# Residual adds moved between Pool and VectorE, and the order of norms and of one slab, in a transformer block

**Profile.** How to read it: one execution, slowest core, us unless ns; L and a number is a source line. 1 busy time by engine, 2 the same in 40 slices (tenths; PEclk the granted TensorE clock), 3 DMA queues, 4 the chain that set the end, 5 groups by cost and what they waited for, 6 DMA issues and landing times.

```text
span 2783.7 us, 42261 instructions; the slowest of 8 cores (2760.2 to 2783.7 us)
## 1 busy us (share of the span) xinstructions
PE 2635.4 (95%) x12528; PEld 1158.7 (42%) x12528; DVE 1632.5 (59%) x2162; ACT 1262.6 (45%) x2063; POOL 677.9 (24%) x539
## 2 busy tenths in 40 slices
PE   4999999999998999989989999998999989999998
PEld 1444444344443444434434444443444434444444
DVE  5667425756667667642467673275666767767413
ACT  3334334456676233433533533444667752353333
POOL 0153162100000115325232351440000010235123
PEclk9999999999999999999999999999999999999999
DMA  6795221201001168652286842231000104675223
GB/s 177 224 274 176 90 91 61 46 16 31 16 1 46 46 200 265 212 171 91 76 270 215 256 152 76 76 74 33 16 16 16 23 25 135 198 257 188 85 91 107
DMA packets 58070, 321.75 MB, mean 116 GB/s; under 512 B 6528, under 2 KB 6656, under 8 KB 25088
## 3 DMA queue, kind: packets, MB, share of 16 engines
q1 hardware_dynamic: 43648, 281.29, 30.9%
q0 software_dynamic: 14208, 37.75, 6.0%
HBM read 251.92 MB, written 83.89 MB: 121 GB/s over the span
## 4 chain that ended last, share of the span: by engine, by line
PE 79%; DVE 10%; issue 5%; DMA 3%; ACT 2%; POOL 1%; DVEq 0%; SPq 0%; ACTq 0%; POOLq 0%
PE ps L548 29%; PE ps L574 24%; PE ps L637 7%; PE ps L680 4%; PE ps L694 4%; PE ps L633 4%; DVE wb L1032 2%; PE ps L604 2%; DMA xn<-wall 2%; DVE tA L1256 1%; PE ps L472 1%; PE ps L710 1%; PE ps L495 1%; PE ps L461 1%; DVE wb L1062 1%
## 5 line engine op out<-in xcount | busy, mean ns | idle before, releaser
L548 PE MATMUL ps<-xn,wb 128*128 128x512 bf16 x4096 | 928.3, 383 | 28.4 <-DVE wb L1032 17.5
L574 PE MATMUL ps<-arena,wb 128*128 128x512 bf16 x3584 | 792.3, 381 | 8.8 <-DVE R L1092 7.8
L548 PEld LDWEIGHTS ps<-xn,wb 128*128 128x128 bf16 x4096 | 402.4, 99 | 537.1 <-issue 73.9
L833 ACT ACTIVATE arena<-ps,small 128x512 bf16<-128x512 f32 x512 | 351.4, 687 | 515.4 <-PE ps L548 515.3
L1329 POOL TENSOR_TENSOR R<-R,pb 128x512 f32<-128x512 f32 x192 | 258.8, 1349 | 1167.7 <-ACT pb L853 1158.6
L574 PEld LDWEIGHTS ps<-arena,wb 128*128 128x128 bf16 x3584 | 352.0, 98 | 447.7 <-issue 35.2
L1032 DVE SCALAR_TENSOR_TENSOR wb<-ps,oddc,xn 128x512 bf16<-128x512 f32 x512 | 347.2, 743 | 179.3 <-PE ps L495 104.1
L931 ACT ACTIVATE pb<-ps,negm 128x512 bf16<-128x512 f32 (+3 forms) x640 | 372.0, 623 | 157.7 <-PE ps L680 107.3
L1073 DVE TENSOR_TENSOR arena<-arena 128x1024 bf16<-128x1024 bf16 x64 | 45.2, 706 | 438.0 <-ACT arena L833 438.0
L853 ACT ACTIVATE pb<-ps 128x512 f32<-128x512 f32 x192 | 114.7, 597 | 349.6 <-PE ps L574 349.6
L637 PE MATMUL ps<-xn,wb 128*128 128x512 bf16 x1024 | 257.2, 386 | 15.9 <-ACT arena L897 14.8
(11 more groups left out here) (101 smaller groups left out, 2114.2 us busy)
## 6 DMA issues: line engine op xcount, KB each, us to landing
xn<-wall SPq DMA_DIRECT2D x128, 1024.0 KB, 7.4
kept<-wb SPq DMA_DIRECT2D x64, 1024.0 KB, 9.9
wb<-kept SPq DMA_DIRECT2D x64, 1024.0 KB, 4.9
wb<-wall POOLq DMA_DIRECT2D x16, 1024.0 KB, 8.8
outT<-R POOLq DMA_DIRECT2D x24, 512.0 KB, 7.8
R<-xT SPq DMA_DIRECT2D x16, 512.0 KB, 13.0
R<-xT POOLq DMA_DIRECT2D x16, 512.0 KB, 10.7
outT<-R SPq DMA_DIRECT2D x16, 256.0 KB, 6.4
```

Source lines behind the costliest of these rows:

```text
L548: m = pe.matmul(ps[i][:, :], wt[:, cc * 512 + i * 128: cc * 512 + (i + 1) * 128], xsl(st, cc, t0 + nh * 512), start=(cc == 0), stop=(cc == ...
L574: m = pe.matmul(ps[b][:, :], wt[:, x % 2 * 512 + x // 2 * 128: x % 2 * 512 + x // 2 * 128 + 128], act_block(blk, x), start=(pos in (0, 1, ...
L833: act.activation(dst, ps[i][:, :], AF.Gelu, bias=b1c[:, hc:hc + 1]).then_inc(g["gelu"].sem, g["gelu"].up((f, ti, p, n, nh, i)))
```

**Timings so far.**

| | before |
|---|---|
| median of 3 runs | 2782.63 us |
| the profiled execution, its time | 2785.36 us |
| its span on the slowest core | 2783.7 us |
| spans of the 8 cores | 2760.2 to 2783.7 us |
| TensorE (PE) busy | 2635.4 us, 95% |
| VectorE (DVE) busy | 1632.5 us, 59% |
| ScalarE (ACT) busy | 1262.6 us, 45% |
| Pool busy | 677.9 us, 24% |
| granted TensorE clock, mean by core | 0.979 to 0.989 of full |
| chain of waits, by engine | PE 79%, DVE 10%, issue 5%, DMA 3%, ACT 2%, Pool 1% |

**Reference program.**

```python
def ffn(x, W1, b1, W2, b2, scale):           # D 1024, H 4096
    even, odd = x[:, 1:17][:, ::2], x[:, 1:17][:, 1::2]
    m1 = (even[:, :4, :, None] * odd[:, :4, None, :]).reshape(B, H, D)
    m2 = (even[:, 4:, :, None] * odd[:, 4:, None, :]).reshape(B, D, H)
    h = gelu(x @ W1.T + scale * bsd_bhd(x, m1) + b1)
    return h @ W2.T + scale * bsh_boh(h, m2) + b2

def attn(x):                                 # 8 heads of 128, causal
    xn = x / norm(x) * sqrt(1024) * gamma
    q, k, v = split(xn @ w_qkv.T)
    return softmax(causal(q * 128 ** -0.5 @ k.T)) @ v @ w_out.T

x = x + 0.5 * ffn(layernorm(x))              # x is 16 x 2048 x 1024
x = x + attn(layernorm(x))
x = x + 0.5 * ffn(layernorm(x))
```

**Change tried.** Product 5 joins product 1 as an add on VectorE straight from PSUM, and for p = 0 product 6 too; product 0 goes to ScalarE's eviction and Pool. VectorE adds products 5 (and 6) of pair j - 1 in the turn of pair j, behind S4 and behind the first half of a slab where one is made. The bias goes with products 0, 2, 4, 6. The fourth block's squared mean no longer waits for the third block's norm, its variance is taken after four of that norm's eight parts, and its root is taken at another projection. Head norms of heads 2 to 6 come later in the order. The next sequence's tokens and first slab come earlier.

```diff
-EVICTED = (0, 2, 3, 4, 5, 6)
+EVICTED = ((0, 2, 3, 4), (0, 2, 3, 4, 6))
+ON_DVE = ((1, 5, 6), (1, 5))
+BIASED = (0, 2, 4, 6)
...
-                self.after(1.5, ("sq", kind, h, nb))
+                self.after((4.0, 2.5, 1.5, 1.5)[nb], ("sq", kind, h, nb))
...
-                self.after(3.5, ("norm", kind, h))
+                late = 1.5 if 2 <= h < HEADS - 1 else 0
+                self.after(3.5 + late, ("norm", kind, h))
                 if kind == "k":
                     for t, what in ((5.5, "bound"), (7, "root"), (8.5, "shift")):
-                        self.after(t, (what, h))
+                        self.after(t + 2 * late, (what, h))
...
-AT_MEAN = {6: 1024, 10: 1536}
-AT_MUSQ = {6: 1024, 10: 1536}
-AT_RSTD = {7: 1024, 11: 1536}
+AT_MEAN = {5: 1024, 9: 1536}
+AT_MUSQ = {5: 1024, 9: 1536}
+AT_RSTD = {6: 1024, 13: 1536}
...
-                    if slot == 48:
+                    if slot == 46:
                         turn_tokens("f1", a[1])
-                    if slot == 53:
+                    if slot == 49:
                         even_row((a[1], "f1", 0), 0)
...
-                held["tA"] = last
-                held["rstd"] = last
+                if (st, n0) != ("at", NT):
+                    held["tA"] = last
+                    held["rstd"] = last
...
-                if a[0] == "f1" and a[2] == 0 and slot == 50:
+                if a[0] == "f1" and a[2] == 0 and slot == 47:
                     tokens("f1", a[1])
...
+                if n > 4 and what == "S1":
+                    dve.wait_ge(g["ssum"].sem, g["ssum"].at((f, ti, p, n - 1, "S4")))
...
+                if pos in (1, 5):
+                    dve.wait_ge(g["rap"].sem, g["rap"].at((f, ti, p, j, {1: 0, 5: 2}[pos])))
+                dve.wait_ge(g["m_mm"].sem, g["m_mm"].at(key))
+                b = 3 if PRODUCTS[pos][0] == 0 and j % 2 == 1 else PRODUCTS[pos][0]
+                dve.scalar_tensor_tensor(r, ps[b][:, :], 0.5, r, ALU.mult, ALU.add).then_inc(
+                    g["rad"].sem, g["rad"].up(key))
...
                             if new and j == 3 and p == 0:
                                 make(feed[8], 0)
+                            if j > 0:
+                                residual_add(f, ti, p, j - 1, 5)
+                                if p == 0:
+                                    residual_add(f, ti, p, j - 1, 6)
                             for k, c in todo[:2]:
                                 ln_one(*k, c)
-                            residual_add(f, ti, p, j, 0)
+                            if j == 3 and a and a[0] == "f1" and a[2] == 0:
+                                make_slab((a[1], "f1", 0))
...
-                            if j == 3 and a and a[0] == "f1" and a[2] == 0:
-                                make_slab((a[1], "f1", 0))
+                            if j == 3:
+                                residual_add(f, ti, p, j, 5)
+                                if p == 0:
+                                    residual_add(f, ti, p, j, 6)
...
-                ln_apply("at", seq, 1024)
-                ln_var("at", seq, 1536)
+                for cc in range(CC):
+                    ln_one("at", seq, 1024, cc)
+                    if cc == 3:
+                        ln_var("at", seq, 1536)
                 ln_apply("at", seq, 1536)
...
-                            for pos in range(2, 7):
+                            for pos in EVICTED[p]:
                                 residual_add(f, ti, p, j, pos)
```

More of the change, by code:

```diff
@@ L131, in ev_no @@
 def ev_no(f, ti, p, j, pos):
[L133 to L141, removed]
+    return EV_NO[f, ti, p, j, pos]
+EVICTED = ((0, 2, 3, 4), (0, 2, 3, 4, 6))
+ON_DVE = ((1, 5, 6), (1, 5))
+BIASED = (0, 2, 4, 6)
+EV_KEYS = [((st, seq), ti, p, j, pos) for seq in range(BPC) for st in ("f1", "f2") for ti in range(2)
+           for p in range(2) for j in range(4) for pos in EVICTED[p]]
+EV_NO = {key: n for n, key in enumerate(EV_KEYS)}
 AHEAD = 3
@@ L345, in added @@
             pos = FINAL_POS[oc % 2, (n0 // 512) % 2]
-            name = "rad" if pos == 1 else "rap"
+            name = "rad" if pos in ON_DVE[1] else "rap"
             e.wait_ge(g[name].sem, g[name].at(((st, seq), n0 // NT, 1, oc // 2, pos)))
@@ L577, in ffn @@
                                 m.then_inc(g["m_mm"].sem, g["m_mm"].up((f, ti, p, j, pos)))
-                                freed[b] = ("ev" if pos in EVICTED else "rad", (f, ti, p, j, pos))
+                                freed[b] = ("ev" if pos in EVICTED[p] else "rad", (f, ti, p, j, pos))
                                 side(st, seq, ti, p, 32 + 7 * j + pos)
@@ L838, in ffn @@
                                 b = 3 if bank == 0 and j % 2 == 1 else bank
-                                if pos not in EVICTED:
+                                if pos not in EVICTED[p]:
                                     side(st, seq, ti, p, 32 + 7 * j + pos)
@@ L843, in ffn @@
                                 if no >= NE:
-                                    key = ev_key(no - NE)
-                                    name = "rad" if key[4] < 2 else "rap"
-                                    act.wait_ge(g[name].sem, g[name].at(key))
+                                    act.wait_ge(g["rap"].sem, g["rap"].at(EV_KEYS[no - NE]))
                                 act.wait_ge(g["m_mm"].sem, g["m_mm"].at((f, ti, p, j, pos)))
                                 oc = 2 * j + OUT_OF[pos][0]
-                                if p == 1 and pos in (0, 4, 5, 6):
+                                if p == 1 and pos in BIASED:
                                     i = act.activation(evt[no % NE][:, :], ps[b][:, :], AF.Identity, scale=0.5,
@@ L883, in attn @@
                         scoring, turn = True, 0
-                        for name, pos in (("rad", 1), ("rap", 6)):
+                        for name, pos in (("rad", 5), ("rap", 6)):
                             act.wait_ge(g[name].sem, g[name].at((("f1", seq), 1, 1, 3, pos)))
@@ L1322, in residual_add @@
                 key = (f, ti, p, j, pos)
-                before = {5: 2, 4: 3}.get(pos)
-                if before is not None:
-                    pool.wait_ge(g["rap"].sem, g["rap"].at((f, ti, p, j, before)))
+                if pos == 4:
+                    pool.wait_ge(g["rap"].sem, g["rap"].at((f, ti, p, j, 3)))
                 elif p == 1:
-                    pool.wait_ge(g["rap"].sem, g["rap"].at((f, ti, 0, j, {2: 5, 3: 4, 6: 6}[pos])))
+                    name, before = {0: ("rad", 1), 2: ("rad", 5), 3: ("rap", 4), 6: ("rad", 6)}[pos]
+                    pool.wait_ge(g[name].sem, g[name].at((f, ti, 0, j, before)))
                 pool.wait_ge(g["ev"].sem, g["ev"].at(key))
```

**After the run.** The edit hardly moved the run time (-0.33%).

The kernel after takes 2776.86 us (median of 20 runs). Against runs of the kernel before on the same chips the ratio is 0.9967, with a 95% interval of 0.9953 to 0.9981: faster by 0.33%, about 9 us. The kernel before, run beside it, had a median of 2786.62 us (20 runs).

The account below looks back on a forecast made before the run. The prediction took TensorE to bound the kernel, busy 2635 of 2784 us. From 2782.6 us it took off about 31 us of waits and added 18 us of new ones, giving 2770 us, between 2754 and 2796 us.

Parts of the forecast that it names:

- The variance move: Attention's first projections: ending TensorE's wait for ScalarE's evictions, held up by the fourth block's squared mean, wins nearly all of 14.8 us.
- The bank of product 3: Feed-forwards: VectorE frees the fourth product's bank late, 2.1 us with a long sum run; 0.9 us taken at 20 places, 18 us.
- VectorE's weight sums: Feed-forwards: Pool gets fewer adds, which should shorten VectorE's sums, so 0.9 us is taken per place.
- They are elsewhere in slack: VectorE's adds outside the 20 bank places cost TensorE nothing; the VectorE time of the adds hardly changes.
- The head norms: Later head norms: waits for VectorE of 13.2 and 9.8 us; five of eight heads get more room, winning 11 of 23.
- The slab of the next sequence: The next sequence's first slab, made before the last PSUM add, should give 5 of the 17.5 us of slab waits.
- The sum: Whole kernel: 2782.6 us, less 31 us won, plus 18 us lost, about 2770 us.
- The way and the range: Whole kernel: faster, between 2754 and 2796 us; chance of faster by over 0.2% is 0.60.
- Only its waits can be won: Whole kernel: TensorE is busy 2635 of 2784 us, so only its waits can be won; new ones are lost in full.

**Why the prediction was right, and where it was not.**

The main cause of the result: three moves of like size, one of them the wrong way. Moving the fourth block's squared mean and variance out from behind the third block's norm won 17 us (with that alone put back the kernel took 0.62% more than after). The later head norms won 9 us (with them alone put back, 0.33% more). Adding product 5 on VectorE behind a half slab cost 16 us (with the adds alone put back, 0.58% less), because TensorE then waited 24.0 us in 26 waits for a PSUM bank. 17 + 9 - 16 is 10 us, and 9 were measured; each of the three is uncertain by some 5 to 6 us. None of the net gain is in waits, which rose; it is in TensorE's busy time, by the clock.

The steps, one by one:

- The variance move was forecast to end 14.8 us of waits. Right: the projections of both sequences went from 142.9 to 127.6 us, some 12 us of it waits and 3.4 us TensorE's busy time, since the granted clock no longer falls to half behind each 6.5 us wait.
- The bank of product 3 was forecast to come free too late in 20 places, 0.9 us each, 18 us. Right in place and size: those 20 waits sum to 19.0 us in the slowest core, 0.50 to 2.46 us each, and the feed-forwards take 18.6 us more than with the adds put back. That the half slab in front is the cause was shown by its own run: with the adds put before it the waits fell from 24.0 to 4.9 us and the kernel took 0.48% (13 us) less. VectorE's weight sums got shorter, as forecast: 789 ns on average, not 880 (256 of each).
- "They are elsewhere in slack" failed. Six more waits of 0.55 to 1.21 us, 5.0 us in all, came in the last stage of the first feed-forward of each sequence, where VectorE norms two blocks and makes no slab; putting the adds before the half slab left exactly those. Against that, waits for product 1's bank of up to 4.4 us went (4.5 us on the mean of the cores), which the sum did not have.
- The head norms were forecast to win 11 us of waits. The time came close, 9 us with them alone put back, but by luck, for the mechanism was wrong: TensorE's waits in scoring rose from 41.2 to 43.9 us. The two norm waits fell from 21.2 to 14.3 us there, but 9.7 us of waits of the score matmul for ScalarE's exp came in: in the new order the norm's root stands on ScalarE just in front of the exps that TensorE waits for. With the old order put back those waits were zero. The gain came by the clock instead. With the old order put back TensorE's busy time in scoring was 8.7 us higher than after, and the clock withheld there was worth 11.3 us, not 4.5. In the old order two waits (1.13 and 0.42 us) come within 2 us of each other, and half clock followed behind 22 of 64 such pairs, eight on each core; in the new order there are no such pairs. Between the traces of the kernels before and after scoring shortened by only 3.8 us (667.0 to 663.2): the kernel before, in the same old order, had dips behind 12 of the 64 and 7.9 us of clock withheld.
- The slab of the next sequence was forecast to win 5 us. The wait for slabs at the first matmul fell from 16.8 to 11.4 us on the mean of the cores, but the transposes, moved forward with it, now wait 8.2 us instead of 5.7 for their norm, and the slab's own second row 0.8 us more. About 2 us are left by that count. This part was not run alone, so it stays a reading of the two traces; the other three moves already add up to the measured gain, within their uncertainty.
- The sum, 2782.6 - 31 + 18 = 2770 us, against 2776.86 us measured: 13 us of gain forecast, 9 measured. All that was to win was put at 31 us, and with the adds alone put back the kernel is 25 us (0.91%) under the kernel before; the adds were put at 18 us, and they cost 16. The way and the range held by these two, the first of them in part by luck, since the clock supplied what the head norms' waits did not.
- "Only its waits can be won" failed. The sum went by waits alone and put the clock at nothing without a reason. TensorE waits more after the change than before: 156.9 against 151.2 us of idle time on the mean of the cores. Its busy time fell by 9.7 us, of which 3.4 are in the projections and 5.5 in scoring. The mean span fell by only 4.0 us, the slowest core's by 9.5, because the slowest cores before were those that the clock held back most: in scoring alone 15.4 and 13.6 us of clock were withheld on the two cores that took 2783.7 and 2783.5 us, 3.4 to 6.8 us on the others. After, the worst core lost 10.3 us there and the spans lie within 9.4 us of each other, not 23.5. That is one execution of each; over 15 runs of the kernel after the spans of the cores lie 16.0 us apart on average, over 10 runs of the kernel before, partly on other chips, 21.4.

The Trainium skill, "TensorE: Matmul & The Clock Gate", section "Part 1: The HAM clock gate", says that TensorE has two clocks, 1.2 and 2.4 GHz, and drops to the lower when it was not busy. The traces agree for the levels, and for the fall in a long wait: in a wait of 6.51 us the granted clock went from 1.00 to 0.50. That dips also stood behind two waits of 1.13 and 0.42 us within 2 us of each other is these traces' own.

**What to carry to other kernels.**

Before moving the release of a PSUM bank to another engine, write down what stands in front of it in that engine's order and when the bank is wanted next: here 2.7 us of half a slab in front of a 0.7 us add cost 13 us in a kernel of 2777. Price a wait of TensorE with what the clock does behind it, and look for short waits that lie close together: with nearly the same total of waits (43.9 us against 42.4), spread out, scoring was 8 us shorter here. And judge a kernel on eight cores by the slowest, since a dip that only some cores take sets the time of all.

**What the runs showed of the hardware.**

An add on VectorE with both inputs in SBUF can be held for as long as Pool works without a pause. In the kernel before, timelines of VectorE and of Pool:

```profile
1177.68 6.76 DVE L1095 TENSOR_TENSOR R<-R,pb 128x512 f32<-128x512 f32 x1
```

```profile
1177.71 1.29 POOL L1329 TENSOR_TENSOR R<-R,pb 128x512 f32<-128x512 f32 x1
1178.96 1.26 POOL L1314 TENSOR_TENSOR xn<-tA,rstd 128x512 bf16<-128x512 f32 x1
1180.18 1.26 POOL L1329 TENSOR_TENSOR R<-R,pb 128x512 f32<-128x512 f32 x1
1181.41 1.26 POOL L1314 TENSOR_TENSOR xn<-tB,rstd 128x512 bf16<-128x512 f32 x1
1182.63 1.25 POOL L1329 TENSOR_TENSOR R<-R,pb 128x512 f32<-128x512 f32 x1
```

The add, 0.69 us at the median, took 6.76 us and ended 0.6 us after the fifth Pool instruction in a row; this is behind the 4.4 us wait for product 1's bank in that kernel. Of the 64 such adds on this core 31 took more than 0.9 us. An add of the same size with one input in PSUM was not held up: 53 of the 160 in the kernel after ran while Pool did, and none took more than 0.693 us. The adds of the kernel before with both inputs in SBUF, then all adds of the kernel after (ns, shortest/median/longest):

```profile
L1095 DVE TENSOR_TENSOR R<-R,pb x64: 677/693/6847, 124.2 to 2767.2; 128x512 f32<-128x512 f32 x64
```

```profile
L1091 DVE SCALAR_TENSOR_TENSOR R<-ps,R x160: 674/682/693, 130.6 to 2765.5; 128x512 f32<-128x512 f32 x160
```

The Trainium skill, "SBUF — State Buffer", section "SBUF: two separate sides", says that a VectorE operation with two SBUF inputs and a GpSimd operation lock a shared pair of ports against each other, each "for the whole instruction". The rows agree in kind, and show more: the VectorE add did not get its turn between Pool instructions, but waited for five of them. So the moved adds bought even lengths, 160 adds of 0.67 to 0.69 us, but no gain in time is shown for it: with the adds put in front of the half slab the kernel's ratio to the kernel before was 0.9919, with the adds put back as they were 0.9909.
